# Quarter-band loads of x, four places for stored strips, and new step orders in a software-pipelined deformable-convolution kernel

**Profiler page.** How to read it: one execution, slowest core, us unless ns; L and a number is a source line. 1 busy time by engine, 2 the same in 40 slices (tenths; PEclk the granted TensorE clock), 3 DMA queues, 4 the chain that set the end, 5 groups by cost and what they waited for, 6 DMA issues and landing times.

```text
span 2744.2 us, 67646 instructions
## 1 busy us (share of the span) xinstructions
PE 2131.3 (78%) x21747; PEld 1327.1 (48%) x21747; DVE 2183.3 (80%) x2775; ACT 1635.8 (60%) x3541; POOL 1651.7 (60%) x2752
## 2 busy tenths in 40 slices
PE   6955569764647887888888888888888888888886
PEld 2411124211125565565666566566555656655664
DVE  8777867696978888888788887888878788888882
ACT  3565745585626665666666566666556666656662
POOL 6947570093937566566656566666656566665663
PEclk9978779887868999999999999999999999999999
DMA  6700028201006668777667877766777776678775
GB/s 244 270 0 24 21 98 296 106 1 42 0 1 151 162 175 176 178 189 189 168 163 179 177 181 187 188 165 173 174 170 175 179 194 168 175 173 176 183 193 150
DMA packets 310281, 412.71 MB, mean 150 GB/s; under 512 B 29508, under 2 KB 244040, under 8 KB 297928
## 3 DMA queue, kind: packets, MB, share of 16 engines
q1 hardware_dynamic: 236488, 378.33, 48.6%
q10 hardware_dynamic: 73728, 33.59, 9.9%
HBM read 267.88 MB, written 76.81 MB: 126 GB/s over the span
## 4 chain that ended last, share of the span: by engine, by line
issue 18%; POOL 18%; DVE 14%; DMA 11%; PE 8%; SPq 4%; POOLq 1%; DVEq 1%; ACT 1%; ACTq 0%
DVE strip L1314 7%; DMA V<-values 6%; DMA out<-ob 4%; POOL T L556 4%; SPq L428 3%; DVE T L1335 3%; POOL T L552 3%; POOL T L554 2%; PE strip L912 2%; PE strip L944 2%; POOL Wb L573 2%; POOL xn L580 1%; POOL Wb L570 1%; POOL Wb L571 1%; DVE xn L1293 1%
## 5 line engine op out<-in xcount | busy, mean ns | idle before, releaser
L944 PE MATMUL strip<-A,V 120*32 120x64 f32 x16384 | 528.1, 299 | 166.6 <-DMA V<-values 101.3
L1314 DVE SCALAR_TENSOR_TENSOR strip<-z,dw,strip 128x512 f32<-128x512 f32 x768 | 578.8, 754 | 61.7 <-PE strip L912 42.2
L944 PEld LDWEIGHTS strip<-A,V 120*32 120x32 f32 x16384 | 474.5, 133 | 206.5 <-issue 167.0
L1335 DVE TENSOR_TENSOR T<-hat 128x648 f32<-128x648 f32 x512 | 508.0, 1032 | 28.7 <-POOL Wb L573 27.5
L552 POOL TENSOR_TENSOR T<-T 128x144 f32<-128x144 f32 x256 | 157.7, 616 | 614.0 <-DVE T L1335 614.0
L736 ACT ACTIVATE hat<-omb 128x288 f32<-128x288 f32 x256 | 104.7, 409 | 530.0 <-PE omb L904 507.6
L955 PE MATMUL strip<-O,op 128*128 128x512 f32 x512 | 271.5, 656 | 95.3 <-DVE ob L1350 95.2
L505 POOL TENSOR_TENSOR WT<-V,A 128x512 f32<-128x512 f32 x128 | 162.6, 1272 | 283.6 <-DVE V L1148 283.6
L912 PE MATMUL strip<-z,dwd 128*128 128x512 f32 x512 | 256.8, 625 | 32.6 <-DVE dwb L1317 19.6
L773 ACT ACTIVATE z<-z,zab 128x128 f32<-128x128 f32 x576 | 234.4, 482 | 64.3 <-DMA z<-in_xz 49.0
L904 PE MATMUL omb<-om_t,dwb 128*128 128x216 f32 x1024 | 272.1, 391 | 0.0
(11 more groups left out here) (191 smaller groups left out, 4082.4 us busy)
## 6 DMA issues: line engine op xcount, KB each, us to landing
V<-values SPq DMA_DIRECT2D x256, 480.0 KB
A<-in_xb SPq DMA_DIRECT2D x64, 1024.0 KB, 4.9
z<-in_xz SPq DMA_DIRECT2D x32, 1152.0 KB, 9.0
xn<-in_xp SPq DMA_DIRECT2D x32, 1024.0 KB, 6.7
values<-vrow SPq DMA_DIRECT2D x128, 256.0 KB
A<-WT SPq DMA_DIRECT2D x512, 64.0 KB, 7.0
A<-WT ACTq DMA_DIRECT2D x512, 64.0 KB, 6.7
out<-ob SPq DMA_DIRECT2D x128, 256.0 KB, 6.5
```

The source lines that it names most:

```text
L944: mm = nc.tensor.matmul(av_ps[32 * j:32 * j + 32, s % SG, n * 64:(n + 1) * 64], V[0:IN, v0 + 32 * j:v0 + 32 * j + 32], A_p[0:IN, :, :, j, ...
L1314: own.did_as(nc.vector.scalar_tensor_tensor(out=acc, in0=src, scalar=dw[:, k:k + 1], in1=acc, op0=ALU.mult, op1=ALU.add), "depthwise")
L1335: ins = nc.vector.tensor_tensor(dst, y, x, ALU.mult)
```

**Timings so far.**

- time, median of 3 runs: 2751.0 us (2745.82 to 2756.19)
- profiled execution, its time: 2746.03 us
- its span: 2744.2 us
- VectorE (DVE) busy: 2183.3 us, 80%
- TensorE (PE) matmul busy: 2131.3 us, 78%
- ScalarE (ACT) busy: 1635.8 us, 60%
- GpSimd (POOL) busy: 1651.7 us, 60%

**Reference program.**

```python
# per image, after the state-space part and the norms; groups G=8, taps P=9
v      = xn @ vp_w.T + vp_b                       # values, one vector per pixel
dw     = depthwise_conv3x3(x_normed, dw_w) + dw_b
om     = dw @ om_w.T + om_b                       # offsets (x, y) and a mask per group and tap
...
acc    = corner(y0, x0) + corner(y0, x1) + corner(y1, x0) + corner(y1, x1)   # bilinear samples of v
out    = einsum('nglpc,nglp->nglc', acc, m)       # nine masked samples summed
return out @ op_w.T + op_b + residual
```

**Modification.** The load of `xn` becomes four transfers of four rows each, and that of `z` four of about four rows, each quarter with its own semaphore. A quarter of `xn` is asked for once TensorE has read the same quarter of the band before for its values and the residual has been taken; a quarter of `z` once the depthwise steps that read it are done. VectorE's `scale` and ScalarE's `turned` wait for their quarter alone. `ob` gets four places instead of two, one per strip of a band, with a semaphore each, so `final` waits for the store of the same strip one band earlier. The lists of all queues are put in another order: those of SyncE, GpSimd (now one band ahead for some windows), ScalarE with its own transfers, TensorE and VectorE. The computation is the same.

```diff
-POOL_AHEAD = 0
+POOL_AHEAD = 1
...
-        ob = sb("ob", [128, 2, 512])
+        ob = sb("ob", [128, NO, 512])
...
-        x_in, z_in, xn_ready, zero_out, dw_ready, zab_ready, taps_ready, z_ready = (sem(n) for n in "x_in z_in xn_ready zero_out dw_ready zab_ready taps_ready z_ready".split())
+        xn_ready, zero_out, dw_ready, zab_ready, taps_ready, z_ready = (sem(n) for n in "xn_ready zero_out dw_ready zab_ready taps_ready z_ready".split())
+        x_in, z_in = [sem(f"x_in{i}") for i in range(NV)], [sem(f"z_in{i}") for i in range(NQ)]
...
                 next_weights(layer)
             sp.wait_ge(zero_out, 16 * 4 * NB)
 
-            def load_turned(t, *_):
-                wait(sp, dw_ready, NQ * t)
+            def load_turned(t, q, *_):
+
+                wait(sp, dw_ready, NQ * (t - 1) + min(q + 2, NQ))
                 sp.sem_inc(v_asked, 1)
-                sp.dma_start(z[:, :, 1:1 + H], xz[bass.ds(t, 1)].rearrange("a p r w -> (a p) r w")).then_inc(z_in, 16)
-
-            def load(t, *_):
-                wait(sp, v_ready, NV * t)
+                r0, r1 = QR * q + 2 * (q > 0), QR * (q + 1) + 2
+                sp.dma_start(z[:, r0:r1, 1:1 + H], xz[bass.ds(t, 1)].rearrange("a p r w -> (a p) r w")[:, r0:r1, :]).then_inc(z_in[q], 16)
+
+            def load(t, k, *_):
+
+                wait(sp, v_ready, NV * (t - 1) + k + 1)
+                sp.sem_inc(v_asked, 1)
                 wait(sp, res_ready, t)
                 sp.sem_inc(v_asked, 1)
-                sp.dma_start(xn[:, :, :].rearrange("p r w -> p (r w)"), xp[bass.ds(t, 1)].rearrange("a p r w -> (a p) (r w)")).then_inc(x_in, 16)
+                n0, n1 = QR * k * W, QR * (k + 1) * W
+                sp.dma_start(xn[:, :, :].rearrange("p r w -> p (r w)")[:, n0:n1],
+                            xp[bass.ds(t, 1)].rearrange("a p r w -> (a p) (r w)")[:, n0:n1]).then_inc(x_in[k], 16)
 
             def band_start(t):
 
...
                 sp.wait_ge(out_ready, NO * t + s + 1)
                 sp.sem_inc(v_asked, 1)
                 strip = out[bass.ds(t, 1)].rearrange("a p s n -> (a p) s n")[:, s, :]
-                sp.dma_start(strip, ob[:, s % 2, :]).then_inc(out_dma[s % 2], 16)
-
-
-            ORDER = [(write_values, 0, 2), (load_values, 7, 1), (write_values, 1, 2), (load_values, 0, 2), (load_values, 1, 2),
-                     (store, 3, 0), (store, 0, 1), (load_weights, 0, 2), (store, 1, 1), (load_weights, 1, 2), (write_values, 2, 2),
-                     (load_values, 2, 2), (write_values, 3, 2), (load_values, 3, 2), (load, 0, 3), (load_turned, 0, 4), (load_values, 4, 2),
-                     (store, 2, 1), (load_values, 5, 2), (load_values, 6, 2)]
+                sp.dma_start(strip, ob[:, s, :]).then_inc(out_dma[s], 16)
+
+
+            ORDER = [(load, 1, 2), (load, 2, 2), (load_values, 7, 1), (store, 1, 0), (load, 3, 2), (store, 2, 0), (load_turned, 0, 4),
+                     (store, 3, 0), (store, 0, 1), (load_values, 0, 2), (load_weights, 0, 2), (load_weights, 1, 2), (write_values, 1, 2),
+                     (load_turned, 1, 4), (write_values, 2, 2), (load_values, 1, 2), (load_values, 2, 2), (write_values, 3, 2),
+                     (load_values, 3, 2), (load, 0, 3), (load_values, 4, 2), (load_turned, 2, 4), (load_values, 5, 2), (load_turned, 3, 4),
+                     (load_values, 6, 2), (write_values, 0, 3)]
 
             def band(t):
                 starts = [band_start(t + ahead) for ahead in range(SP_AHEAD + 1)]
...
-            for i in range(2):
-                sp.wait_ge(out_dma[i], 16 * 2 * NT)
+            for i in range(NO):
+                sp.wait_ge(out_dma[i], 16 * NT)
...
-            ORDER = [(window, 0, 0), (window, 1, 0), (window, 2, 0), (window, 3, 0), (shift, 0, 0), (window, 4, 0), (shift, 1, 0),
-                     (window, 5, 0), (window, 6, 0), (window, 7, 0), (shift, 2, 0), (shift, 3, 0)]
+            ORDER = [(shift, 0, 0), (window, 5, 0), (window, 6, 0), (window, 7, 0), (shift, 1, 0), (window, 0, 1), (window, 1, 1),
+                     (shift, 2, 0), (shift, 3, 0), (window, 2, 1), (window, 3, 1), (window, 4, 1)]
...
 
             def turned(t, q):
 
+                act.wait_ge(z_in[q], 16 * (t + 1))
                 if q == 0:
-                    act.wait_ge(z_in, 16 * (t + 1))
                     act.wait_ge(zab_ready, t + 1)
                 for r in range(QR * q + 2 * (q > 0), QR * (q + 1) + 2):
                     row = z[:, r, 1:1 + H]
...
-            ORDER = [(weights_t, 6, 1), (evict, 6, 0), (evict, 7, 0), (weights_t, 7, 1), (load_lower, 0, 1), (load_lower, 1, 1),
-                     (load_lower, 2, 1), (load_lower, 3, 1), (hats, 2, 2), (residual, 0, 1), (evict, 0, 1), (evict, 1, 1), (hats, 3, 2),
-                     (weights_t, 0, 2), (hats, 4, 2), (evict, 2, 1), (weights_t, 1, 2), (hats, 5, 2), (turned, 0, 3), (evict, 3, 1),
-                     (weights_t, 2, 2), (hats, 6, 2), (turned, 1, 3), (evict, 4, 1), (turned, 2, 3), (weights_t, 3, 2), (hats, 7, 2),
-                     (turned, 3, 3), (weights_t, 4, 2), (hats, 0, 3), (weights_t, 5, 2), (evict, 5, 1), (hats, 1, 3)]
+            ORDER = [(weights_t, 3, 1), (evict, 2, 0), (hats, 7, 1), (evict, 3, 0), (weights_t, 4, 1), (evict, 4, 0), (turned, 2, 2),
+                     (turned, 3, 2), (weights_t, 5, 1), (hats, 0, 2), (weights_t, 6, 1), (hats, 1, 2), (evict, 5, 0), (hats, 2, 2),
+                     (weights_t, 7, 1), (load_lower, 0, 1), (load_lower, 1, 1), (load_lower, 2, 1), (evict, 6, 0), (evict, 7, 0),
+                     (load_lower, 3, 1), (hats, 3, 2), (hats, 4, 2), (weights_t, 0, 2), (turned, 0, 3), (evict, 0, 1), (weights_t, 1, 2),
+                     (residual, 0, 1), (evict, 1, 1), (weights_t, 2, 2), (hats, 5, 2), (hats, 6, 2), (turned, 1, 3)]
...
-            ORDER = [(apply, 5, 0), (offsets, 7, 1), (values, 1, 1), (project, 1, 0), (transposed, 4, 1), (taps, 1, 2), (offsets, 0, 2),
-                     (offsets, 1, 2), (transposed, 5, 1), (apply, 6, 0), (transposed, 6, 1), (apply, 7, 0), (transposed, 7, 1),
-                     (taps, 2, 2), (values, 2, 1), (project, 2, 0), (project, 3, 0), (offsets, 2, 2), (taps, 3, 2), (transposed, 0, 2),
-                     (values, 3, 1), (offsets, 3, 2), (offsets, 4, 2), (apply, 0, 1), (apply, 1, 1), (apply, 2, 1), (project, 0, 1),
-                     (transposed, 1, 2), (offsets, 5, 2), (apply, 3, 1), (transposed, 2, 2), (apply, 4, 1), (offsets, 6, 2), (values, 0, 2),
-                     (taps, 0, 3), (transposed, 3, 2)]
+            ORDER = [(offsets, 4, 2), (project, 3, 0), (values, 3, 1), (offsets, 5, 2), (apply, 0, 1), (transposed, 1, 2), (offsets, 6, 2),
+                     (taps, 0, 3), (transposed, 2, 2), (apply, 1, 1), (apply, 2, 1), (project, 0, 1), (transposed, 3, 2), (apply, 3, 1),
+                     (offsets, 7, 2), (values, 0, 2), (taps, 1, 3), (transposed, 4, 2), (apply, 4, 1), (offsets, 0, 3), (transposed, 5, 2),
+                     (apply, 5, 1), (offsets, 1, 3), (transposed, 6, 2), (apply, 6, 1), (offsets, 2, 3), (transposed, 7, 2), (apply, 7, 1),
+                     (taps, 2, 3), (project, 1, 1), (values, 1, 2), (offsets, 3, 3), (project, 2, 1), (transposed, 0, 3), (values, 2, 2),
+                     (taps, 3, 3)]
...
 
 
             def scale(t, k, own):
-                dve.wait_ge(x_in, 16 * (t + 1))
+                dve.wait_ge(x_in[k], 16 * (t + 1))
                 rows = xn[:, QR * k:QR * (k + 1), :]
                 nc.vector.tensor_tensor(rows, rows, alpha[:, bass.ds(t // BI, 1), :].broadcast_to([128, QR, W]), ALU.mult).then_inc(xn_scaled, 1)
 
...
             def final(t, s, _):
                 dve.wait_ge(proj_ready, NO * t + s + 1)
                 dve.wait_ge(res_ready, t + 1)
-                wait(dve, out_dma[s % 2], 16 * (2 * t + s // 2))
+                wait(dve, out_dma[s], 16 * t)
                 r = res[:, QR * s:QR * (s + 1), :].rearrange("p a b -> p (a b)")
-                nc.vector.tensor_tensor(ob[:, s % 2, :], proj_ps, r, ALU.add).then_inc(out_ready, 1)
+                nc.vector.tensor_tensor(ob[:, s, :], proj_ps, r, ALU.add).then_inc(out_ready, 1)
 
             dve.wait_ge(prep, 6)
             PER = NQ * (P9 - NTAP - 1)
 
-            ORDER = [(products, 6, 1), (scale, 2, 1), (masked, 7, 1), (bias, 1, 1), (products, 7, 1), (columns, 0, 3), (depthwise, 2, 2),
-                     (depthwise, 3, 2), (scale, 3, 1), (masked, 0, 2), (masked, 1, 2), (products, 0, 2), (final, 1, 0), (depthwise, 4, 2),
-                     (final, 2, 0), (depthwise, 5, 2), (bias, 2, 1), (final, 3, 0), (products, 1, 2), (masked, 2, 2), (bias, 3, 1),
-                     (depthwise, 6, 2), (products, 2, 2), (depthwise, 7, 2), (masked, 3, 2), (products, 3, 2), (masked, 4, 2),
-                     (scale, 0, 2), (products, 4, 2), (masked, 5, 2), (products, 5, 2), (scale, 1, 2), (final, 0, 1), (bias, 0, 2),
-                     (depthwise, 0, 3), (masked, 6, 2), (depthwise, 1, 3)]
```

(9 more changed lines are left out.)

**Outcome.** Run time went down by 2.8%.

The kernel after takes 2671.7 us (median of 4 runs, 2660.4 to 2682.5) against 2748.4 us before (4 runs beside it): a ratio of 0.9718, 95% interval 0.9691 to 0.9744, 77 us less.

What follows compares the result with a forecast made beforehand. The bound was taken as the nearly full VectorE and TensorE queues and the waits in-order queues give each other. From 2751 us, 92 gained less 22 for new waits gave 2751 - 70 = 2681 us, range 2610 to 2750.

Steps and rivals of the forecast that it cites:

- the wait for a store as 92 us of gain: VectorE's `final` waits 2.9 us a band for a store to leave `ob`; four places remove it, 92 us over 32 bands.
- The step on the loads: Quarter loads hardly cost bytes and can shorten TensorE's wait for `V`, 53.4 us in 16 bands; no separate gain given.
- The step on new waits: New orders may shorten VectorE's 43.4 us wait for the hats but open waits elsewhere; 22 us given back for new waits.

**Why the prediction was right in size and wrong in its reason.**

**The size.** Forecast were 2681 us, in a range of 2610 to 2750, and faster with a chance of 0.72; measured were 2671.7 us, 77 us less where 70 were forecast. The main cause of this is not the one that was named.

**The main cause is the new orders.** With four places and quarter loads but the old orders the kernel took 2763.1 us beside 2747.2 for the kernel before; with the new orders added, which is the whole change, 2671.7. The orders are worth 91 us, the rest of the change costs 16. What they do is seen over the same 960 us of the main stage, between these two kernels, which differ in the orders alone: TensorE's wait for the values `V` falls from 62.2 to 17.1 us, its wait for VectorE's last step of a strip (`final`) from 43.6 to 8.3, VectorE's wait for the hats (the interpolation weights that ScalarE prepares) from 99.1 to 18.4. SyncE's queue stood 184.2 us for VectorE in front of its writes of the values and stands 51.5 after; reloads of `V` stand behind these writes in the list, which is likely why `V` comes sooner, but no run changed this alone. All lists were changed together, so how much each contributes was not measured.

**The step that failed: the wait for a store as 92 us of gain.** The prediction took the 2.9 us a band that VectorE stood until a store had left its place, times 32 bands, as time that four places give back. (Over the whole kernel this wait is 117.8 us.) Four places alone gave 2745.1 us beside 2747.2 without them, a ratio of 0.9996 (0.9979 to 1.0014). The wait did vanish, but VectorE's wait for the hats rose from 43.4 to 106.6 us and TensorE's for the weights from 26.9 to 70.2 in 16 bands. TensorE now stands longer for the reload of the weights; ScalarE, whose next step is to take TensorE's result, waits for that 81.0 us instead of 42.0, and the hats behind it come late to VectorE. With the new orders and each strip's store issued soon after the strip is finished, two places took 2566.8 us and four 2567.6. The places are worth nothing in either order. With the old orders and half of the weights' reload left out, four places took 2650.1 us and two 2661.2, with intervals that overlap. A wait that ends in front of another wait is not a term of the sum.

**The step on the loads** said that the quarters hardly cost bytes and may shorten the wait for `V`. The bytes are the same, but the packets rose from 310281 to 393226, and alone the quarters took 2768.3 us, 21 us more than before; the wait for `V` rose from 53.4 to 61.7 us. They are needed, though, as the orders stand: with the new orders and whole loads, in the one placing that was tried, the kernel took 2912.1 us, with ScalarE waiting 191.1 us in 15 bands for the whole `z`.

**The step on new waits** gave back 22 us and said that the orders may open waits elsewhere. That new waits cost time was right, and the term was far too small. TensorE's wait for the weights grew from 26.9 us in 16 bands to 75.6 in 17. The orders did not open it: with four places and quarter loads in the old orders it was 63.8 us already. They kept it, however, as the new list of SyncE issues four stores of 256 KB, with quarter loads among them, just ahead of the weights' reload. With three of the stores moved to where their strips are finished the median landing of the reload fell from 7.8 to 4.5 us, that wait disappeared, and the kernel took 2567.6 us. The late stores thus cost 104 us of a gain that would have been 181. The stores alone need not delay the reload: with all four left ahead of it and whole loads elsewhere in the list in place of the quarters, it landed in 4.2 us, in a kernel that was slower by the wait for the whole `z`. By the Trainium skill, "DMA: Bandwidth & Descriptors", section "Issuing engines are not separate DMA queues", transfers of all issuing engines run on the same 16 DMA engines and interleave; the trace agrees, since the median landing of the half of the reload that ScalarE issues fell from 7.5 to 4.4 us when only SyncE's list was changed.

**Both errors met.** The store's wait was counted at 92 us and gave none; the orders were counted at nothing of their own and gave 91, of which the rest of the change took back some 16. That the sum came within 10 us of the time is a coincidence of the two.

**What the places are for.** By a reading of the lists, late stores need them: in the new list the stores of strips 1 to 3 stand behind the write of the first values of the band two ahead, which waits for a step in VectorE's next body, while with two places VectorE's last `final` of this body would wait for the store of strip 1. This would be a circle; no run tried it. But the late stores are just the part of the order that costs time. Put later still, right behind the weights' reload, they were too late even for four places: VectorE's last step of a strip waited 11.5 us a band for the store of that strip one band earlier, and the kernel took 2865.5 us.

**What to carry to other kernels.**

Before a wait is counted as gain, look at what the same engine and its neighbour wait for next in the same band: if everybody then meets at a reload with one buffer, an earlier arrival only lengthens the wait there. A kernel with that one part of the change shows it. When lists of all queues are changed together, count the order of the transfer queue as a term of its own, and see what stands right ahead of the transfer that everybody waits for; here stores that nobody waited for did best spread out, away from other traffic, and still soon enough for their places. More buffers for a store are worth having only if the wait for it is not followed by another that ends as late.

**What was not expected of the hardware.**

Moving three stores of a band in one list changed the time by 4%. The DMA engines were busy for 0.87 of the stretch at 187 GB/s in the kernel after, and for only 0.81 at 198 GB/s with early stores: the same bytes took less of their time when the stores and the quarter loads did not go out together ahead of the reload.

The wait for the weights costs TensorE twice. In the kernel after TensorE was busy for 0.94 us of 1550 to 1555 us, and the granted clock fell from 1.00 (2.4 GHz) to 0.71 in that piece and 0.60 in the next, so part of each is at the lower level of 1.2 GHz; at the same phase with early stores it stayed at 1.00, and over 960 us it was 0.96 after, 0.94 before and 1.00 with early stores. The Trainium skill, "TensorE: Matmul & The Clock Gate", section "What's actually happening", tells of a gate with these two levels that goes by how busy the engine has been of late; these rows agree.

Loading in quarters instead of whole raised the packets under 2 KB from 244040 to 320840, 2400 a band, at the same bytes. Nearly all of these come from `z`: by the sizes of the packets in the traces before and after, 192 of 6144 bytes a band are gone and 2304 of 512 bytes are there in their place. The load of `xn` went from 128 packets of 8192 bytes to 512 of 2048. Cutting a transfer can thus change the size of its packets, and not only their order.
